# Selective scan and FFN in units of 256 tokens instead of 512

### What is the reference?

```python
A = -jnp.exp(A_log)                                   # (512, 16)
xp = jnp.einsum('bld,rd->blr', x, x_proj_w)           # 16 + 16 + 16
dt_in, B, C = xp[..., :16], xp[..., 16:32], xp[..., 32:]
dt = jax.nn.softplus(jnp.einsum('blr,dr->bld', dt_in, dt_proj_w) + dt_proj_b)
dA = jnp.exp(dt[..., None] * A)
dBx = dt[..., None] * B[:, :, None, :] * x[..., None]
# over the tokens of a sequence: h = dA_t * h + dBx_t ; y_t = einsum('bdn,bn->bd', h, C_t)
x = layernorm(x + y + D * x)
g, u = dequant(x, gate_wq, gate_scale), dequant(x, up_wq, up_scale)   # INTER = 1792
x = layernorm(x + dequant(silu(g) * u, down_wq, down_scale))
```

### What does the change do?

A unit is 256 tokens, half a sequence. Eight rounds scan, and the FFN follows one unit behind. The second half of a sequence starts from the states kept at the first half's last token: GpSimd copies them, multiplies them with the first decay, and adds the product to the first column of dBx. One scan instruction covers the four channel blocks of a unit (4 x 256). E (dA) has two buffers, dBx and h have four, x, u and acc more; B rows come two states at a time. A gate or up step is a pair of tiles (2 x 256 columns) in one PSUM bank. Smaller constants move: x times D goes from VectorE to GpSimd, and the max over the scales is taken before the first scan.

```diff
-TC, KC = SEQ // P, D // P
+KC = D // P
+TU = 256
+UC = TU // P
+NU = BATCH * SEQ // TU
+GU = {3: (("G", 0), ("G", 1)), 4: (("U", 0),), 5: (("U", 1),),
+      6: (("G", 2), ("G", 3)), 7: (("U", 2),), 8: (("U", 3),),
+      9: (("G", 4), ("G", 5)), 10: (("U", 4),), 11: (("U", 5),),
+      12: (("G", 6),), 13: (("U", 6),)}
+DOWN_AT = {13: (0, 6), 14: (6, 20), 15: (20, 34), 16: (34, 48), 17: (48, 56)}
...
-        dBx = sb("dBx", [P, 2, KC, SEQ])
-        h = sb("h", [P, 2, KC, SEQ])
+        Bb = sb("Bb", [P, 4, 2, TU])
+        dBx = sb("dBx", [P, 4, KC, TU])
+        h = sb("h", [P, 4, KC, TU])
+        sg = sb("sg", [P, 8, TU])
+        hf = sb("hf", [P, 4, 2, TU])
...
-        E = ctx.enter_context(nc.psum_tensor("psE", [P, KC, SEQ], fp32))
+        E = ctx.enter_context(nc.psum_tensor("psE", [P, 2, KC, TU], fp32))
...
+            def pair(kind, q, p):                       # PE
+                ps = fill(kind, q, p)
...
+                for i in (0, 1):
+                    t = 2 * p + i
+                    for k in range(KC):
+                        for part in (xh, xl):
+                            last = nc.tensor.matmul(ps[:, i * TU:(i + 1) * TU], w16[:, k, t * P:(t + 1) * P], part[:, k, :],
+                                                    start=(k == 0 and part is xh), stop=(k == KC - 1 and part is xl))
+                last.then_inc(done, 1)
...
+                    if 0 <= j < NS * NU:                # PE, slot s of round r, j = NS * r + s - 1
+                        h_to_tok(j, 0)
+                        h_to_tok(j, 1)
+                    if ends and s + NS in DOWN_AT:
+                        down(r - 2, *DOWN_AT[s + NS])
...
+                    if ffn and s in GU:
+                        for kind, p in GU[s]:
+                            pair(kind, r - 1, p)
...
+            def exps(j):                                # ACT
+                wait(act, scan_done, j - 1)
+                q, n = j // NS, j % NS
+                for k in range(KC):
+                    nc.scalar.activation(E[:, j % 2, k, 1:TU], dt_chan[:, q % 2, k, 1:TU], ACT.Exp,
+                                         scale=A[:, k, n:n + 1]).then_inc(dA_ready, 1)
...
+                        exps(j + 1)                     # ACT, slot s of round r
...
+                    if ffn and s in (4, 7, 10):
...
+                        silus(r - 1, {4: 0, 7: 2, 10: 4}[s])
+                        silus(r - 1, {4: 1, 7: 3, 10: 5}[s])
...
+            def keep_last(j):                           # POOL
+                pool.wait_ge(scan_done, j + 1)
+                q, n = j // NS, j % NS
+                wait(pool, carry_set, q)
+                nc.gpsimd.tensor_scalar(h_last[:, :, n], h[:, j % 4, :, TU - 1], 1.0, None, ALU.mult).then_inc(hl_set, 1)
...
+            def carries(q, n0, n1):
...
+                nc.gpsimd.tensor_tensor(carry[:, :, n0:n1], h_last[:, :, n0:n1], dA_0[:, :, n0:n1], ALU.mult
+                                        ).then_inc(carry_set, 1)
+
+            def dBx_of(j):
+                q, n = j // NS, j % NS
+                pool.wait_ge(u_set, q + 1)
+                pool.wait_ge(b_in[j // 2 % 4], 16 * (j // 8) + 16)
+                wait(pool, scan_done, j - 3)
+                nc.gpsimd.tensor_tensor(dBx[:, j % 4], u_chan[:, q % 2],
+                                        Bb[:, j // 2 % 4, j % 2:j % 2 + 1, :].to_broadcast([P, KC, TU]), ALU.mult
+                                        ).then_inc(dBx_mul, 1)
+                if q % 2 == 1:
+                    pool.wait_ge(dBx_mul, j + 1)
+                    pool.wait_ge(carry_set, q if n < 12 else q + 1)
+                    nc.gpsimd.tensor_tensor(dBx[:, j % 4, :, 0], dBx[:, j % 4, :, 0], carry[:, :, n], ALU.add
+                                            ).then_inc(dBx_sum, 1)
...
+                    if j + 2 < NS * NU:                 # POOL, slot s of round r
+                        dBx_of(j + 2)
+                    if 1 <= j <= NS * NU and ((j - 1) // NS) % 2 == 0:
+                        keep_last(j - 1)
...
+            def scan(j):                                # DVE
+                if (j // NS) % 2 == 1:
+                    dve.wait_ge(dBx_sum, sums(j))
+                else:
+                    dve.wait_ge(dBx_mul, j + 1)
...
+                dve.wait_ge(dA_ready, 4 * j + 4)
+                wait(dve, H_done, 2 * j - 6)
+                if j >= 4:
+                    wait(dve, hl_set, lasts(j - 4))
+                nc.vector.tensor_tensor_scan(h[:, j % 4].rearrange("p k t -> p (k t)"),
+                                             E[:, j % 2].rearrange("p k t -> p (k t)"),
+                                             dBx[:, j % 4].rearrange("p k t -> p (k t)"), 0.0,
+                                             ALU.mult, ALU.add).then_inc(scan_done, 1)
...
+                    if scans:                           # DVE, slot s of round r
+                        scan(j)
...
+                    if ffn and s in (5, 8, 11, 14):
+                        pair_h(r - 1, {5: 0, 8: 2, 11: 4, 14: 6}[s])
...
+                    if 1 <= j <= NS * NU:
+                        add(j - 1, 0)
+                        add(j - 1, 1)
...
+                    if ffn and s in (5, 8, 11):
+                        pair_h(r - 1, {5: 1, 8: 3, 11: 5}[s])
```

More of the change, by code:

```diff
@@ L22 @@
 AXX = mybir.AxisListType.X
[L26 to L36, removed]
+GU = {3: (("G", 0), ("G", 1)), 4: (("U", 0),), 5: (("U", 1),),
+      6: (("G", 2), ("G", 3)), 7: (("U", 2),), 8: (("U", 3),),
+      9: (("G", 4), ("G", 5)), 10: (("U", 4),), 11: (("U", 5),),
+      12: (("G", 6),), 13: (("U", 6),)}
+DT_AT = {5: 0, 8: 1}
+DOWN_AT = {13: (0, 6), 14: (6, 20), 15: (20, 34), 16: (34, 48), 17: (48, 56)}
 def psum_uses():
     order = []
[L42 to L48, removed]
+    for r in range(NU + 1):
+        ffn, setup = r >= 1, r + 1 < NU
+        for s in range(NS):
+            if setup and s == 1:
+                order += [("xp", r + 1, 0)]
             if ffn and s == 2:
-                order += [("x2T", r, k) for k in range(KC)]
+                order += [("x2T", r - 1, 0), ("x2T", r - 1, 1)]
+            if ffn and s in GU:
+                order += [(kind, r - 1, p) for kind, p in GU[s]]
             if setup and s in DT_AT:
                 order += [("dt", r + 1, DT_AT[s])]
[L53 to L58, removed]
             if ffn and s == 13:
-                order += [("down", r, 1)]
+                order += [("down", r - 1, 0)]
             if ffn and s == 15:
-                order += [("down", r, 2)]
+                order += [("down", r - 1, 1)]
     return order
@@ L124, in build @@
[L124 to L128, removed]
-        E = ctx.enter_context(nc.psum_tensor("psE", [P, KC, SEQ], fp32))
-        H = [ctx.enter_context(nc.psum_tensor(f"psH{i}", [P, D], fp32)) for i in range(2)]
+        x_tok = sb("x_tok", [P, 2, UC, D])
+        x_chan = sb("x_chan", [P, 2, KC, TU])
@@ new lines, in build @@
+        dt_chan = sb("dt_chan", [P, 2, KC, TU])
+        u_chan = sb("u_chan", [P, 2, KC, TU])
+        C_tok = sb("C_tok", [P, 2, UC, NS])
+        acc = sb("acc", [P, 3, UC, D])
+        xp = sb("xp", [XR, TU])
+        dtin = sb("dtin", [RK + 1, TU])
+        h_last = sb("h_last", [P, KC, NS])
+        A_dt = sb("A_dt", [P, KC, NS])
+        dA_0 = sb("dA_0", [P, KC, NS])
+        carry = sb("carry", [P, KC, NS])
+        st = sb("st", [P, UC, 6])
+        mv = sb("mv", [P, UC, 2])
+        ve = sb("ve", [P, UC])
@@ L246, in _, with rows_out, b_pair @@
-            rows_out(0)
[L247 to L250, removed]
+            def rows_out(q):
+                sp.wait_ge(xp_set, q + 1)
+                sp.dma_start(B_dram[q % 2], xp[RK + NS:XR, :]).then_inc(b_out, 16)
+            def b_pair(m):
+                q, n = m // 8, 2 * (m % 8)
+                wait(sp, dBx_mul, 2 * m - 6)
+                if m == 4:
+                    sp.wait_ge(dBx_half, 1)
+                if n == 0:
+                    sp.wait_ge(b_out, 16 * (q + 1))
+                sp.dma_start(Bb[:, m % 4], B_dram[q % 2:q % 2 + 1, n:n + 2, :].to_broadcast([P, 2, TU])
+                             ).then_inc(b_in[m % 4], 16)
@@ L251, in _ @@
+            sp.dma_start(ident[:], identity).then_inc(id_in, 16)
+            load_tok(0)
+            load_weights(0)
+            rows_out(0)
+            for m in range(4):
+                b_pair(m)
+            load_weights(1)
+            load_chan(1)
+            load_weights(2)
+            load_tok(1)
+            load_weights(3)
             for r, scans, ffn, ends, setup in rounds():
-                for s in range(NS if r <= BATCH else 4):
-                    if scans and NS * r + s + 3 < NS * BATCH:
-                        b_slot(NS * r + s + 3)
+                for s in range(NS if r <= NU else 5):
+                    if scans and s % 2 == 0 and r * 8 + s // 2 + 4 < 8 * NU:
+                        b_pair(r * 8 + s // 2 + 4)
@@ L255, in _ @@
```

(208 more changed lines are left out.)

701 lines of the change are left out of this document (270 added, 431 removed).

### Where does the old version spend its time?

The page is one execution under the profiler, slowest core; times in us unless marked ns, Lnnn a source line. Parts: engine busy times, 40 slices in busy tenths (PEclk is TensorE's granted clock), DMA queues, the critical chain, the costliest instruction groups (busy, mean ns, idle before and its releaser), DMA issues.

```text
span 700.3 us, 7432 instructions
## 1 busy us (share of the span) xinstructions
PE 535.7 (76%) x2512; PEld 299.2 (43%) x2512; DVE 563.4 (80%) x594; ACT 410.0 (59%) x580; POOL 467.2 (67%) x235
## 2 busy tenths in 40 slices
PE   5047266644897899967888999956988989689995
PEld 1024144433443455533545454525544445334442
DVE  1999399999989898979979898899899899622222
ACT  4438286752689887525788868336586762243311
POOL 0742698997647988997577988986487774412243
PEclk9556555555799999998799999985899999879999
DMA  7544334102200101023200110020100000000001
GB/s 223 212 157 164 130 120 150 32 31 90 91 30 31 32 31 31 31 76 113 67 31 32 31 32 30 16 71 30 50 31 33 28 1 1 30 31 0 1 2 60
DMA packets 20937, 41.76 MB, mean 60 GB/s; under 512 B 3281, under 2 KB 3409, under 8 KB 20898
## 3 DMA queue, kind: packets, MB, share of 16 engines
q1 hardware_dynamic: 19808, 41.11, 17.5%
q10 hardware_dynamic: 1090, 0.17, 0.1%
HBM read 36.95 MB, written 4.33 MB: 59 GB/s over the span
## 4 chain that ended last, share of the span: by engine, by line
PE 40%; DVE 22%; issue 15%; ACT 14%; POOL 8%; DVEq 1%; DMA 0%; POOLq 0%; ACTq 0%
PE psF L291 17%; PE psH L285 11%; DVE h L671 9%; DVE acc L685 6%; PE psF L349 6%; ACT psE L406 3%; POOL dBx L560 3%; ACT L462 2%; ACT sh L462 2%; PE psF L311 2%; PE psF L330 1%; POOL u_chan L566 1%; PE psF L324 1%; ACT acc L446 1%; ACT L406 1%
## 5 line engine op out<-in xcount | busy, mean ns | idle before, releaser
L560 POOL TENSOR_TENSOR dBx<-u_chan,Bb 128x2048 f32<-128x2048 f32 x63 | 286.5, 4548 | 90.4 <-DVE h L671 89.7
L671 DVE TENSOR_TENSOR_SCAN h<-psE,dBx 128x1024 f32<-128x1024 f32 x128 | 291.3, 2276 | 11.2 <-POOL dBx L560 11.1
L406 ACT ACTIVATE psE<-dt_chan,A 128x511 f32<-128x511 f32 x256 | 165.6, 680 | 183.7 <-DVE h L671 183.2
L285 PE MATMUL psH<-ident,h 128*128 128x128 f32 x1024 | 180.0, 327 | 115.4 <-DVE acc L685 94.9
L285 PEld LDWEIGHTS psH<-ident,h 128*128 128x128 f32 x1024 | 145.1, 169 | 166.2 <-DVE acc L685 98.8
L685 DVE SCALAR_TENSOR_TENSOR acc<-psH,C_tok,acc 128x512 f32<-128x512 f32 x240 | 166.3, 734 | 4.2 <-PE psH L285 4.2
L592 POOL TENSOR_TENSOR hp<-sh,hp 128x512 f16<-128x512 f32 x56 | 63.8, 1158 | 61.9 <-ACT hp L468 61.9
L349 PE MATMUL psF<-wd,hp 128*128 128x512 f16 x448 | 103.0, 384 | 0.0
L291 PE MATMUL psF<-xh,wu 128*128 128x512 f16 x224 | 89.1, 398 | 14.8 <-ACT sh L462 13.1
L712 DVE SCALAR_TENSOR_TENSOR sh<-psF,us_sb,sh 128x512 f32<-128x512 f32 x56 | 41.6, 743 | 64.9 <-PE psF L291 42.9
L291 PE MATMUL psF<-xh,wg 128*128 128x512 f16 x224 | 89.3, 399 | 1.6 <-DVE xl L701 1.6
(11 more groups left out here) (89 smaller groups left out, 420.7 us busy)
## 6 DMA issues: line engine op xcount, KB each, us to landing
Bb<-B_rows SPq DMA_DIRECT2D x64, 256.0 KB, 3.2
x_chan<-in_x_chan SPq DMA_DIRECT2D x16, 256.0 KB, 3.8
x_tok<-in_x SPq DMA_DIRECT2D x4, 1024.0 KB, 5.7
out_y<-sh SPq DMA_DIRECT2D x16, 256.0 KB, 2.0
hp<-in_wg SPq DMA_DIRECT2D x4, 896.0 KB, 5.9
hp<-in_wu SPq DMA_DIRECT2D x4, 896.0 KB, 6.7
hp<-in_wd SPq DMA_DIRECT2D x4, 768.0 KB, 4.7
hp<-in_wd SPq DMA_DIRECT2D x1, 512.0 KB, 3.3
```

Of the source, the lines that this page charges most:

```text
L285: last = nc.tensor.transpose(H[c % 2][:, k * P:(k + 1) * P], h[:, g % 2, k, c * P:(c + 1) * P], ident[:])
L406: nc.scalar.activation(E[:, k, 1:SEQ], dt_chan[:, (g // NS) % 2, k, 1:SEQ], ACT.Exp, scale=A[:, k, g % NS:g % NS + 1]).then_inc(dA_ready, 1)
L560: nc.gpsimd.tensor_tensor(dBx[:, g % 2, :, :], u_chan[:], Bb[:, s % 4:s % 4 + 1, :].to_broadcast([P, KC, SEQ]), ALU.mult).then_inc(dBx_rea ...
L671: nc.vector.tensor_tensor_scan(h[:, g % 2, ks, :].rearrange("p k t -> p (k t)"), E[:, ks, :].rearrange("p k t -> p (k t)"), dBx[:, g % 2, ...
```

### What were the times without the change?

| | |
|---|---|
| time, median of 3 runs | 706.01 us (705.27 to 710.49) |
| profiled execution, its time and span | 702.05 us, 700.3 us |
| busy: PE, PE weight load | 535.7 us (76%), 299.2 us (43%) |
| busy: DVE, POOL, ACT | 563.4 us (80%), 467.2 us (67%), 410.0 us (59%) |
| chain that ended last, by engine | PE 40%, DVE 22%, issue 15%, ACT 14%, POOL 8% |
| instructions | 7432 |

### Faster or slower?

New time over old: 1.0163, so slower.

The changed kernel takes 717.22 us (median, 715.14 to 720.25); the kernel before, beside it on the same chip, takes 705.64 us. The ratio is 1.0163, 95% interval [1.0087, 1.0240]: slower by 0.9 to 2.4%.

What follows compares the result with a forecast made beforehand. It held that nothing is slack in steady rounds, VectorE busiest (131 of 145 us). 706 - 38 (exposed FFN) + 7 (more scanning beside an FFN) - 8 (head) + 14 (hand-overs) = 681 us, 8 times in 10 between 655 and 714.

Steps and rivals of the forecast that it cites:

- the allowance for smaller steps: Hand-overs between engines, twice as frequent with smaller instructions: 2 us for each of seven units, 14 us more.
- half a round more under an FFN: Scanning stretch: half a round more of scanning has an FFN beside it, put at 7 us more.
- ScalarE at 121 us per 512 tokens: Steady rounds: halved exponentials add 14 us per 512 tokens, with the SiLUs 18, so 121 of 146; still fits.
- An exponential of 255 columns: ScalarE: 255 elements in PSUM should take some 450 ns where 511 took 680, as about 200 ns are fixed.
- The prediction's way to a slower kernel: TensorE: 256-column FFN matmuls keep their pace, its queue delays transposes; unit 80 us or more, about 725 us; slower 0.13.
- The exposed FFN at the end: After the last scan: FFN of 256 tokens, not 512; TensorE's 80 us halved, about 57 us left, 38 less.
- The head: Start of the kernel: works on 256 tokens instead of 512, estimated 8 us less.
- The carry of the states between units: GpSimd: two tiny carry operations per state, some 8 us, which still fit.

### Why was the prediction wrong?

**The step that failed is the allowance for smaller steps.** The prediction took it that a unit of 256 tokens lasts as long as half a round before, 73 us, since every engine's busy time still fits, and added 2 us of hand-overs for each of seven units, 14 us in all. A unit took 82.3 us, half a round before 73.05, so the term is 7 x (82.3 - 73.05) = 65 us, 51 more than allowed. Against this the end was 47 us shorter where 38 were forecast. The forecast was -25 us, the profiled spans give +18.1: the difference of 43 is 51 and 1 (half a round more under an FFN, 8 us for 7) less 9.

**Main cause.** ScalarE's softplus and Ln did not shrink with the slot: they still come in instructions of 512 columns, 2.9 us at a time, and 3.7 us for the Ln between two table loads of 1.28 us. A slot (the work of one of the 16 states) now needs 3.5 us on VectorE, and in it ScalarE needs 1.7 for four exponentials; a lump of 3 us beside them overruns the slot. Before, a slot was at least 7.0 us long, its exponentials took 2.7, and no scan waited for them (of the scans' 11.2 us of idle time 11.1 are one wait for dBx). The overrun reaches VectorE twice. The next scan waits for its exponentials, 37.7 us in the whole execution. And the gate, queued behind the lump and its own table loads, comes late; TensorE stands in order before the up product, 76.5 us in the whole execution and up to 7.3 us at a time, and with it stand the transposes and the gate product. With softplus and Ln cut to one column the kernel took 662.89 us instead of 717.22: the scan's wait fell from 37.7 to 2.0 us and the gate product's from 64.8 to 30.6. A unit fell to 74.1 us: 8.2 of the 9.2 us that it had lost. With Relu in place of the gate's SiLU, and so without its table loads, a unit won 5.6 us, and with the up matmuls one slot later on TensorE 4.3; the three together won 8.4. So the gains do not add: each shortens the same wait for the gate (76.5 us to 32.7 with softplus cut, to 50.2 and to 22.4), and taking softplus and Ln out was nearly enough alone. This was shown by leaving the work out, softplus and Ln together, not by a kernel that does it in smaller pieces.

**Why a sum of busy times did not show it.** The forecast put ScalarE at 121 us per 512 tokens; two units show 2 x 60.4 = 121. That it "fits" was true and did not help: at 72% busy it still made scan and gate late, since what counts is the longest stretch of other work between two groups of exponentials beside the time that one slot leaves. An exponential of 255 columns took 463 ns (forecast 450). Two wide ones in place of the four took 47 us off ScalarE and 14.5 off the kernel; taking the SiLU's table loads away took 79 off ScalarE and about 37 off the kernel.

**The route to the other side.** The prediction's way to a slower kernel had a unit of 80 us or more and 725 us in all, by matmuls of 256 columns whose pace does not halve. The numbers came near what was measured, but by luck, as that mechanism is not there: at full clock these matmuls follow each other after 0.109 us, those of 512 columns before after 0.216 us. What it had right is TensorE's in-order queue delaying the transposes; it stood for ScalarE's gate and not for weights. Moving the up pairs one slot away from their gate pairs, with nothing left out, gave 691.73 us, 2.1% under the kernel before (interval 1.6 to 2.5%).

**What was right.** The exposed FFN at the end halves: from the start of the last scan to the end 108.2 us became 61.0. The 38 us forecast were too few because they halved 80 us of TensorE's work in a stretch that began 13 us after the last scan's start; from that start TensorE is busy 92.6 us before and 50.4 after. The head is 7.7 us shorter (forecast 8). Half a round more under an FFN costs 8 us (forecast 7): 73.05 - (136.0 - 71.2), the last two being the first round before and the first unit after, without an FFN. For the 7 and the 8 us the prediction gives no working, so that they came out is in part luck. The carry of the states between units costs nothing that can be measured: without it the kernel took 721.57 us.

### What carries over to other kernels?

When steps are halved, list what does not halve on each engine (table loads, instructions over a whole row, work per unit) and hold the longest lump between two pieces of the pacing chain against the time that the new step leaves, not the sum against the period. Then look at what stands in order behind a consumer that this lump delays; a slot's distance between a PSUM write and the reuse of its bank was worth 3.6% here (717.22 to 691.73 us). Here a kernel with every engine busy 72 to 82% of a step was slower than one that waits longer at its end.

### What did the runs show of the hardware that was not expected?

Weight loads cost nothing visible with 256 columns, at full clock: 1792 loads of 106 to 109 ns lie beside 1792 matmuls that follow each other after 109 ns. Here a wait cost TensorE twice. After the longest wait for the gate, 7.33 us of standing, the 16 matmuls of the next up pair follow each other after 0.21 us, and the granted clock of that stretch (PEclk, the third number from the end) is 0.50, the 1.2 GHz of the two levels, as the windows of the kernel after show for the wait, the pair and the work behind it:

```profile
476.80:484.10 7.30, 0.00 (x0) 0.00 (x0) 4.90 (x4) 7.23 (x12) 7.14 (x6) 0.65 0.00 0
484.10:487.40 3.30, 3.29 (x16) 2.36 (x17) 0.18 (x1) 3.27 (x7) 3.14 (x5) 0.50 0.22 79
488.00:492.00 4.00, 4.00 (x33) 3.75 (x32) 2.92 (x7) 2.20 (x5) 3.92 (x4) 0.84 0.00 0
```

The pair that takes 16 x 0.11 = 1.8 us at full clock took 3.4, and the gate product waited for it (3.46 us). With softplus cut, where the waits for the gate are 2.0 us at the longest, the mean granted clock of the profiled execution is 0.908 instead of 0.838; how much of that run's gain came by the clock was not separated.

A table load takes 1283 ns, and the next instruction starts at once (476.47 + 1.28 = 477.75, next at 477.77). The Trainium skill, "ScalarE: Activation LUTs", section "What ACT_TABLE_LOAD costs", gives the same 1283 ns and adds a drain of about 1380 ns for each switch; the trace shows the first and no room for the second, ahead of the load (475.85 + 0.61 = 476.46) or behind it.
